# Stacks copied within SBUF, maxima and exponentials over four heads at a time, TensorE steps in chunks, new instruction orders

### Which function is being tuned?

```python
x = layernorm(x + attn0(x))    # 32 query heads of 8, 8 key heads, full softmax
x = layernorm(x + ffn0(x))     # 256 -> 768 -> 256, weights through float8, silu(gate) * up
x = layernorm(x + attn1(x))    # 16 query heads of 16, 8 key heads
x = layernorm(x + ffn1(x))     # 256 -> 688 -> 256, weights from a table of 16 values
# attn: softmax(q k^T / sqrt(dh)) v, then the output projection; everything in float32
```

### What was edited?

- The stacks are copied from QP and KP straight into QS and KS inside SBUF, one part at a time as soon as it is ready. The rows of a stack are reordered, padded to 62 in layer 0, and VectorE zeroes QS and KS0 and sets the rows of ones at the start.
- SC and MM become one buffer each, of 1,024 columns in two banks. A max step fills four heads' worth with four matmuls and VectorE reduces them in one instruction; a score step is two matmuls and one exponential. In layer 0 neighbouring matmuls take rows 0 on and 64 on in turn.
- The maxima are split into two bf16 parts by VectorE before they are turned, so that ScalarE has one copy and the DMA half as many writes.
- q, kv, wo, gu and pv are divided into chunks that can stand apart in TensorE's order, and all orders are rewritten.

```diff
 NPROD = len(Q_PART)
-STACK = tuple(NPROD * d for d in DH)
+STRIDE = (8, NPROD)
...
 PB_UNITS = 6
-NSC = 2
...
 FILL = ("q", "kv", "mt", "turn", "back", "wo", "tr", "gu", "down")
...
-        "kv.0@0 kv.1@1 q.0@2 q.1@0 q.2@2 kv.2@1 q.3@1 max.0.0 max.0.1 max.0.2 max.0.3 max.0.4 max.0.5 max.0.6 max.0.7 "
-        "max.0.8 max.0.9 max.0.10 max.0.11 max.0.12 max.0.13 max.0.14 max.0.15 max.0.16 mt.0.0@0 max.0.17 max.0.18 "
...
+        "kv.0.0@0 kv.0.1 q.0.0@1 q.0.1 kv.1.0@2 kv.1.1 q.1.0@0 q.1.1 q.2.0@1 q.2.1 max.0.0 max.0.1 kv.2.0@2 kv.2.1 "
+        "max.0.2 q.3.0@0 q.3.1 max.0.3 max.0.4 max.0.5 max.0.6 max.0.7 max.0.8 mt.0.0@1 max.0.9 max.0.10 score.0.0 "
+        "max.0.11 score.0.1 max.0.12 score.0.2 max.0.13 score.0.3 max.0.14 score.0.4 pv.0.0.0 pv.0.0.1 score.0.5 "
+        "max.0.15 pv.0.0.2 pv.0.0.3 score.0.6 max.1.0 mt.0.1@2 score.0.7 max.1.1 pv.0.1.0 score.0.8 max.1.2 pv.0.1.1 "
...
+def fill_of(step):
+
+    return step[:-1] if step[0] in CHUNKS else step
...
-        SC = [pb(f"SC{i}", [P, 2, S]) for i in range(NSC)]
-        MM = [pb(f"MM{i}", [P, 2, S]) for i in range(NMM)]
...
+        SC = pb("SC", [P, 4, S])
+        MM = pb("MM", [P, 4, S])
...
-        dq = nc.dram_tensor("dq", (JOBS, 3, D, S), BF16, kind="Internal").ap()
-        dk = nc.dram_tensor("dk", (JOBS, 3, P, S), BF16, kind="Internal").ap()
...
-                if kind == "q":
-                    j = step[1]
-                    sp.wait_ge(q_parts, j + 1)
-                    sp.dma_start(dq[j].rearrange("a (m p) s -> p a m s", p=P),
-                                 QP[:, :, :].rearrange("p a (m s) -> p a m s", m=2)).then_inc(dq_wr, 16)
-                elif kind == "qstack":
-                    j = step[1]
-                    sp.wait_ge(dq_wr, 16 * (j + 1))
+                if kind in ("qstack", "kstack"):
+                    _, j, part = step
+                    l = layer(j)
+                    sp.wait_ge(stacks_set, 1)
...
-                        for i, n in ((0, 3), (3, 2), (5, 1)):
-                            dh = DH[layer(j)]
-                            lo = 64 * half + dh * i
-                            src = dq[j, Q_PART[i]].rearrange("(f d o h) s -> f d o (h s)", f=halves(j), o=1, d=dh)
-                            sp.dma_start(QS[lo:lo + dh * n, j % NST, :, :].rearrange("p h s -> p (h s)"),
-                                         src[half].broadcast_to((dh, n, 16 * S))
-                                         ).then_inc(stack_in[j % NST], 16)
-                elif kind == "kv":
-                    j = step[1]
-                    dh = DH[layer(j)]
-                    nk = KV[layer(j)] * dh
-                    sp.wait_ge(k_parts, j + 1)
-                    sp.dma_start(dk[j, :, 0:nk, :].rearrange("a p s -> p a s"),
-                                 KP[0:nk, :, :]).then_inc(dk_wr, 16)
...
+                        sp.wait_ge(score_mm, unit0(j - NST + 1))
+                    if kind == "qstack":
+                        sp.wait_ge((q_hi, q_mid, q_parts)[part], j + 1)
+                        for n in range(NPROD):
+                            if Q_PART[n] == part:
+                                sp.dma_start(QS[n:16 * STRIDE[l]:STRIDE[l], j % NST, :, :],
+                                             QP[:, part, :]).then_inc(q_in[j % NST], 16)
+                    else:
+                        nk = KV[l] * DH[l]
+                        sp.wait_ge((k_hi, k_mid, k_parts)[part], j + 1)
+                        for n in range(NPROD):
+                            if K_PART[n] == part:
+                                sp.dma_start(keys(j)[n:16 * STRIDE[l]:STRIDE[l], j % NST, :, :],
+                                             KP[0:nk, part, :]).then_inc(k_in[j % NST], 16)
...
-                        for part in range(2):
-                            row = 64 * half + STACK[layer(j)] + part
-                            sp.dma_start(QS[row:row + 1, j % NST, w * p:w * p + w, :],
-                                         MP[w * half:w * half + w, n % 2, part, :]).then_inc(m_rows[n % 2], 16)
+
+                        row = 64 * half + STACK[layer(j)]
+                        sp.dma_start(QS[row:row + 2, j % NST, 8 * p:8 * p + 8, :],
+                                     MP[16 * half:16 * half + 16, n % 2, :]).then_inc(m_rows[n % 2], 16)
...
+                    unit, kt = unit0(j) + 2 * (v // 2), v % 2
...
+                    act.activation(PB[:, unit % PB_UNITS:unit % PB_UNITS + 2, kt, :, :],
+                                   SC[:, :, :].rearrange("p (f e) s -> p f e s", f=2), ACT.Exp,
                                    scale=DH[layer(j)] ** -0.5).then_inc(exp_done, 1)
...
+            dve.memset(QS[:, :, :, :], 0.0)
+            link(dve.memset(KS0[:, :, :, :], 0.0))
+            dve.wait_ge(const_pool, 1)
+
+            mrow = IDN[:, :].rearrange("p (f r) -> p f r", f=2)[:, :, STACK[0]:STACK[0] + 2]
+            link(dve.tensor_reduce(MROW[:, :], mrow, axis=AX.XY, op=ALU.add))
+            dve.tensor_scalar(IDB[:, :], IDN[:, :], 1.0, None, ALU.mult)
+            ks0 = KS0[:, :, :, :].rearrange("p n h s -> p (n h s)")
+            dve.tensor_scalar(ks0, ks0, MROW[:, 0:1], None, ALU.add).then_inc(stacks_set, 1)
...
+                        dve.wait_ge(m_split, 2 * (j - 1))
+                    m = unit0(j) + u
...
                     dve.wait_ge(max_mm, m + 1)
-                    dve.tensor_reduce(MX[:, j % 2, qt, col:col + 2], MM[m % NMM][:, :, :],
+                    dve.tensor_reduce(mx, MM[:, :, :].rearrange("p (f i) s -> p f i s", f=2),
                                       axis=AX.X, op=ALU.max).then_inc(max_red, 1)
...
+                    m, w = 2 * j + p, HEADS[layer(j)] // 2
+                    dve.wait_ge(max_red, unit0(j) + UNITS[layer(j)] // 2 * (p + 1))
+                    if m >= 2:
+                        dve.wait_ge(mt_ready, m - 1)
+
+                    mx = MX[:, j % 2, :, w * p:w * (p + 1)].rearrange("q t (f h) -> q t f h", h=8)
+                    hi, lo = (MS[:, m % 2, :, 0:halves(j), part, :] for part in range(2))
+                    dve.tensor_scalar(hi, mx, -1.0, None, ALU.mult).then_inc(m_hi, 1)
...
+                    dve.scalar_tensor_tensor(out=lo, in0=mx, scalar=-1.0, in1=hi, op0=ALU.mult,
+                                             op1=ALU.subtract).then_inc(m_split, 1)
...
                 elif kind == "max":
-                    _, j, v = step
-                    u, e = v // 2, v % 2
-                    if v == 0:
-                        pe.wait_ge(stack_in[j % NST], stack_count(j))
+                    _, j, u = step
+                    if u == 0:
+                        pe.wait_ge(q_in[j % NST], stack_count(j))
+                        pe.wait_ge(k_in[j % NST], stack_count(j))
                     r = STACK[layer(j)]
-                    m = 2 * unit0(j) + v
-                    if m >= NMM:
-                        pe.wait_ge(max_red, m - NMM + 1)
+                    m = unit0(j) + u
+                    if m >= 1:
+                        pe.wait_ge(max_red, m)
+
                     for i in range(2):
-                        if layer(j) == 0:
-                            g, qt, h = u // 2, u % 2, 2 * e + i
-                        else:
-                            g, qt, h = 2 * (u // 2) + e, u % 2, i
-                        lo, ks, qs = stacked(j, g)
-                        ins = pe.matmul(MM[m % NMM][:, i, :],
-                                        QS[lo:lo + r, j % NST, qs + h, qt * P:(qt + 1) * P],
-                                        keys(j)[lo:lo + r, j % NST, ks, :], start=True, stop=True)
+                        for f in range(2):
+                            if layer(j) == 0:
+                                g, qt, h = 2 * (u // 4) + f, u // 2 % 2, 2 * (u % 2) + i
+                            else:
+                                g, qt, h = 2 * (u // 2) + f, u % 2, i
+                            lo, ks, qs = stacked(j, g)
+                            ins = pe.matmul(MM[:, 2 * f + i, :],
+                                            QS[lo:lo + r, j % NST, qs + h, qt * P:(qt + 1) * P],
+                                            keys(j)[lo:lo + r, j % NST, ks, :], start=True, stop=True)
                     ins.then_inc(max_mm, 1)
...
                 elif kind == "score":
...
+                    n = unit0(j) + v
+                    if n >= 1:
+                        pe.wait_ge(exp_done, n)
+
+                    for f in range(2):
+                        if layer(j) == 0:
+                            g, h = 2 * (2 * (u // 4) + u % 2) + f, 2 * (u // 2 % 2)
+                        else:
+                            g, h = 2 * u + f, 0
+                        lo, ks, qs = stacked(j, g)
+                        ins = pe.matmul(SC[:, 2 * f:2 * f + 2, :],
+                                        keys(j)[lo:lo + r, j % NST, ks, kt * P:(kt + 1) * P],
```

(240 more changed lines are left out.)

60 lines of the change are left out of this document (24 added, 36 removed), and 248 rows, old and new, of the table ORDER.

### What did one profiled run look like?

How to read it: one execution, slowest core, us unless ns; L and a number is a source line. 1 busy time by engine, 2 the same in 40 slices (tenths; PEclk the granted TensorE clock), 3 DMA queues, 4 the chain that set the end, 5 groups by cost and what they waited for, 6 DMA issues and landing times.

```text
span 402.4 us, 7286 instructions
## 1 busy us (share of the span) xinstructions
PE 346.0 (86%) x2464; PEld 221.0 (55%) x2464; DVE 292.6 (73%) x585; ACT 224.1 (56%) x487; POOL 167.9 (42%) x247
## 2 busy tenths in 40 slices
PE   4954859889988988889899899799998999989993
PEld 3732113333443654545556555465767978659992
DVE  1396997898779888787877668878885788536461
ACT  2746106798956766177364757546764366752430
POOL 5567301601173707508342805626452422223553
PEclk9975555589888998898987979999999999999998
DMA  7744430341033100004400160002542610000000
GB/s 229 261 140 120 131 81 0 105 116 47 21 86 89 46 2 22 23 4 132 91 0 2 46 156 24 1 2 82 120 155 89 150 30 3 29 0 19 11 28 26
DMA packets 22532, 27.37 MB, mean 68 GB/s; under 512 B 3168, under 2 KB 20832, under 8 KB 21600
## 3 DMA queue, kind: packets, MB, share of 16 engines
q1 hardware_dynamic: 22352, 24.70, 22.4%
q10 hardware_dynamic: 144, 2.21, 1.4%
HBM read 19.12 MB, written 7.59 MB: 66 GB/s over the span
## 4 chain that ended last, share of the span: by engine, by line
PE 52%; DVE 18%; DMA 7%; issue 7%; ACT 7%; POOL 5%; SPq 3%; DVEq 0%; POOLq 0%; ACTq 0%
PE FB L1120 11%; PE MM L1010 7%; PE SC L1037 7%; PE FB L1130 6%; DVE MX L843 6%; PE FB L1092 5%; PE PV L1053 5%; ACT PB L731 4%; DVE LV L945 3%; PE FB L973 3%; DMA W<-dw 2%; PE FB L987 2%; PE FB L991 2%; DVE HF L903 2%; DVE AA L900 2%
## 5 line engine op out<-in xcount | busy, mean ns | idle before, releaser
L843 DVE TENSOR_REDUCE MX<-MM 128x2 f32<-128x512 f32 x192 | 124.8, 686 | 37.8 <-PE MM L1010 30.9
L731 ACT ACTIVATE PB<-SC 128x512 f32<-128x512 f32 x192 | 106.4, 595 | 33.8 <-PE SC L1037 32.0
L1010 PE MATMUL MM<-KS,QS 48*128 48x256 bf16 (+1 forms) x384 | 76.4, 305 | 10.4 <-DVE MX L843 9.7
L622 POOL TENSOR_TENSOR HL<-HF,HH 128x256 fp32r<-128x256 f32 (+1 forms) x48 | 36.0, 751 | 103.2 <-ACT HH L706 102.7
L1037 PE MATMUL SC<-QS,KS 50*128 50x512 bf16 (+1 forms) x192 | 68.7, 411 | 11.6 <-ACT PB L731 8.3
L640 POOL TENSOR_SCALAR LV<-LB,LD,LT 128x432 f32<-128x432 f32 x80 | 55.7, 708 | 23.5 <-ACT LB L775 22.9
L1010 PEld LDWEIGHTS MM<-KS,QS 48*128 48x128 bf16 (+1 forms) x384 | 29.3, 101 | 48.8 <-DVE MX L843 29.9
L1120 PE MATMUL FB<-XH,W 128*128 128x256 f32 x288 | 54.2, 297 | 1.4 <-DVEq L853 0.8
L1120 PEld LDWEIGHTS FB<-XH,W 128*128 128x128 f32 x288 | 41.7, 192 | 6.2 <-issue 3.3
L945 DVE COPY_PREDICATED LV<-LB,LV 128x432 f32<-128x432 uint8 x70 | 43.9, 689 | 1.7 <-DVE HF L903 1.2
L1053 PE MATMUL PV<-PB,VP 128*32 128x256 f32 x512 | 42.2, 486 | 0.2
(11 more groups left out here) (77 smaller groups left out, 483.2 us busy)
## 6 DMA issues: line engine op xcount, KB each, us to landing
dq<-QP SPq DMA_DIRECT2D x8, 384.0 KB, 2.9
IX<-in_idx SPq DMA_DIRECT2D x10, 216.0 KB, 3.0
dw<-LO SPq DMA_DIRECT2D x10, 216.0 KB, 1.9
W<-dw ACTq DMA_DIRECT2D x1, 2160.0 KB, 7.9
QS<-dq SPq DMA_DIRECT2D x8, 192.0 KB
QS<-dq SPq DMA_DIRECT2D x12, 128.0 KB
QS<-dq SPq DMA_DIRECT2D x4, 384.0 KB
XT<-in_xt SPq DMA_DIRECT2D x4, 256.0 KB, 2.7
```

Of the source, the lines that this page charges most:

```text
L622: pool.tensor_tensor(HL[0:r, i, :], HF[0:r, c % 2, :], HH[0:r, i, :].bitcast(F32), ALU.subtract).then_inc(h_parts, 1)
L731: act.activation(PB[:, unit % PB_UNITS, kt, :, :], SC[n % NSC][:, :, :], ACT.Exp, scale=DH[layer(j)] ** -0.5).then_inc(exp_done, 1)
L843: dve.tensor_reduce(MX[:, j % 2, qt, col:col + 2], MM[m % NMM][:, :, :], axis=AX.X, op=ALU.max).then_inc(max_red, 1)
L1010: ins = pe.matmul(MM[m % NMM][:, i, :], QS[lo:lo + r, j % NST, qs + h, qt * P:(qt + 1) * P], keys(j)[lo:lo + r, j % NST, ks, :], start=Tru ...
```

### What were the times without the change?

| | |
|---|---|
| time, two runs | 399.76 and 406.98 us, median 403.37 |
| profiled execution: time, span | 404.36 us, 402.4 us |
| mean granted TensorE clock | 0.878 |
| TensorE (PE) busy | 346.0 us, 86% |
| VectorE (DVE) busy | 292.6 us, 73% |
| ScalarE (ACT) busy | 224.1 us, 56% |
| GpSimd (POOL) busy | 167.9 us, 42% |
| DMA | 27.37 MB, 68 GB/s on average |

### What happened to the run time?

Run time went down by 4.3%.

| | before | after |
|---|---|---|
| time, median of runs | 406.32 us (10 runs, 399.76 to 412.49) | 385.17 us (11 runs, 381.96 to 388.27) |
| ratio to before, 95% interval | | 0.957 (0.952 to 0.962) |
| profiled execution, span | 402.4 us | 381.9 us |
| mean granted TensorE clock | 0.878 | 0.915 |
| PE busy / rest of the span | 346.0 / 56.4 us | 308.8 / 73.1 us |

The ratio compares fast runs alone, as the ten runs of before spread from 399.8 to 412.5 us: the four within 1.5% of its fastest have a median of 402.4 us, so 385.2 us is 17.2 us less than these and 21.1 us less than the median of all. The kernel is faster by 4.3%, close to the 386 us of the forecast. In the profiled executions, TensorE is busy 37.2 us less and idle 16.7 us more, and the difference, 20.5 us, is the change of the span.

What follows compares the result with a forecast made beforehand. From 40 us on TensorE was taken to bound the kernel, with VectorE close behind. The terms summed as 403 - 20 (overlap) - 4 (wider instructions) - 3 (start) + 10 (lost buffer) = 386 us, range 366 to 408.

Steps and rivals of the forecast that it cites:

- 20 us from the overlap of the row halves: Layer 0's maxima and scores, 102 us of TensorE: full overlap of neighbouring matmuls would halve them; 20 us counted off the end.
- 4 us from half as many, wider reductions and exponentials: Reductions and exponentials drop from 192 each to 96: 10 us of VectorE's and 14 of ScalarE's time, 4 us off the end.
- 3 us net at the start: Start: about 5 us of the stack's DRAM write and read vanish, new memsets hold VectorE; net 3 us less.
- 10 us against, for the lost second buffer: Max steps must wait for the whole previous reduction, and VectorE idles while four matmuls refill both banks; 10 us added.
- The steps cut into chunks were given no term of their own, as they only fill gaps: Chunked steps, said to only fill gaps and to be in the other terms; no separate size.
- The strongest way to slower: Halves do not overlap and half of 96 refills stand bare on VectorE's path: 415 us; slower by over 2% given 0.17.

### Why was the prediction right?

The forecast was 386 us in a range of 366 to 408, and faster by over 2% was given 0.66; 385.2 us were measured. The kernel before took 406.3 us at the median of all its runs and 402.4 us in those that the ratio compares (0.957, 0.952 to 0.962), so the gain is 17.2 us by these. **The main cause is that in layer 0 the matmuls of one max or score step now lie on two halves of TensorE's rows, and in two banks, and run together.** The 256 matmuls of the maxima keep TensorE busy 29.6 us in place of 54.2, the 128 of the scores 27.8 in place of 48.0. With all pairs put on one half and everything else kept, the new kernel took 411.1 us: 25.9 us lost, more than the whole gain. Four maxima matmuls then took 0.61 us and not 0.39, and TensorE was busy 353.0 us over the span, in place of 308.8 (346.0 before). The overlap pays only together with TensorE's new order: under the order of before it was there too, and the kernel took 420.2 us.

The Trainium skill, page "TensorE: Matmul & The Clock Gate", section "The mechanism", says that a weight load overlaps with running matmuls only if it is for other row groups. This trace points the same way: the weight loads of the four together last 0.11 us on two halves and 0.33 on one, and the four matmuls 0.39 and 0.61. It doesn't show whether the loads or the matmuls themselves set the longer time. The page "TensorEngine Tiling (Array Packing)", section "Gotcha 1: PSUM Pressure", adds that different row tiles can't write to one bank at the same time; in the kernel after the halves always wrote to two banks, and no run shows the other case.

Term by term:

- *20 us from the overlap of the row halves.* Right in kind, too small: 25.9 us by the run that took it away. Layer 0 has 64 max and 64 score steps, and a count of steps gives 64 x 0.22 + 64 x 0.21 = 27.5 us at the full clock. The clock isn't kept apart: its mean was 0.915 in the kernel after and 0.872 in that run, and the forecast had no term for it.
- *4 us from half as many, wider reductions and exponentials.* Right at the end: with the narrow ones put back the kernel took 389.6 us, 4.4 more, though the kernel before differed by up to 3.8 us between the sets of runs. The step behind it was too large: 10 and 14 us of VectorE's and ScalarE's time were forecast, and their busy time for this work fell by 7.8 us (124.8 to 117.0) and 8.4 us (106.4 to 98.0). The mean durations (1,219 ns where two took 2 x 686, 1,021 where two took 2 x 595) would give more, but the records of neighbouring narrow instructions overlap.
- *3 us net at the start.* Mis-sized. The first maxima started at 23.8 us in place of 39.6. With the stacks of job 0 alone sent through DRAM, all three parts awaited, they started at 31.3, and the kernel took 393.8 us: 8.6 us for this part alone. The earlier start needs the new orders as well: with the orders of before and the direct copies the first maxima started at 40.1 us. The forecast took 5 us off for the transfers and left the order out. The memsets took 6.5 us and didn't hold up the stacks: VectorE's first fill step started 0.04 us after ScalarE had its input ready.
- *10 us against, for the lost second buffer.* It was not run alone, since a second pair of banks would have to be taken from other steps. What can be seen: TensorE's wait before the max steps rose from 9.7 to 26.5 us over the span, and its total idle time from 56.4 to 73.1 us. The three gains above come to 25.9 + 4.4 + 8.6 = 38.9 us and the kernel gained 17.2, so some 22 us went back, for the single buffer and whatever else changed. This is an estimate that holds if the parts add, and the next point shows that they don't quite: they depend on the order. By it the term was about as much too small as the gains were.
- *The steps cut into chunks were given no term of their own, as they only fill gaps.* This step of the reasoning was wrong. With the 48 steps that stood divided made whole again, and nothing else changed, the kernel took 408.5 us, 23.3 more and no faster than before (ratio 1.010). With one buffer, a step between two refills that outlasts a reduction (1.2 us) or an exponential (1.0) leaves VectorE or ScalarE without work: a whole pv step of 32 matmuls held TensorE 1.9 us at the 2.4 GHz level and 3.6 at the 1.2 GHz level. VectorE's wait for the max matmuls rose from 21.8 to 32.6 us, and ScalarE's wait for pv, which must free PB, from 2.6 to 8.7. TensorE's wait for the exponentials rose from 10.9 to 24.3 us, and its idle time from 73.1 to 94.9. How much of this comes from the steps being whole, and how much from most of their work standing later, wasn't tested. With all the orders of before, chunks together, the new code took 420.2 us, 4.6% slower than the kernel before.

So the direction and the main mechanism were right, and that the number came within 1 us is luck. By the estimate above two errors cancelled: the gains were counted 12 us too low (27 us against 38.9), and what went back about 12 us too low as well (10 against some 22). The strongest way to slower was named as "no overlap" at 415 us, and the run without overlap took 411.1. The other way to slower, a TensorE order too coarse for one buffer, was not seen, and was as near (408.5 us).

The Trainium skill, page "TensorEngine Tiling (Array Packing)", section "PSUM Bottleneck", warns that after tiling has sped TensorE up fourfold, emptying PSUM may become the limit. With two halves one stretch of this trace goes that way: between 80 and 120 us TensorE was busy 36.3 us and VectorE 32.5 before, and 31.4 and 33.0 after. Between 160 and 280 us TensorE stayed the busier of the two in the kernel after, 106.9 us against 101.6.

### What carries over to other kernels?

- Where the contraction uses at most 64 rows, put neighbours on the two halves of the rows, in different banks and inside one step without a semaphore between them. Alternation across separate steps left the union of the maxima at 50.8 of 54.2 us; inside one step it fell to 29.6.
- When two buffers become one wide one, count how long TensorE stays away between refills, and divide its other steps into pieces that don't outlast the consumer's instruction (here 1.07 us for half a pv step, against a reduction of 1.2). Judge such parts together: each of overlap and division, taken away alone, cost the whole gain.
- Where one queue issues in a fixed order, look at what it waits for in front of small urgent transfers: the detour through DRAM cost 8.6 us in one job, and 44.5 us in all eight, where TensorE's wait for the rows of maxima grew from 5.9 to 23.3 us.

### What did the runs show that was not expected?

With each step on one half of the rows, TensorE was busier and got a lower clock. Windows of that run:

```profile
80.00:90.00 10.00, 9.67 (x47) 3.42 (x44) 7.38 (x12) 5.08 (x6) 1.91 (x3) 0.52 0.07 21
...
110.00:120.00 10.00, 9.12 (x34) 3.09 (x33) 5.24 (x9) 3.64 (x5) 0.67 (x1) 0.50 0.07 20
```

The kernel after in the same stretches:

```profile
80.00:90.00 10.00, 6.75 (x68) 2.45 (x68) 9.01 (x16) 4.79 (x7) 4.46 (x6) 0.91 0.30 87
...
110.00:120.00 10.00, 8.84 (x90) 5.92 (x88) 8.91 (x17) 7.31 (x15) 7.15 (x11) 1.00 0.15 48
```

Between 110 and 120 us it stood at the 1.2 GHz level with TensorE busy 9.1 of 10 us, where the kernel after had 2.4 GHz at 8.8. The work in the two stretches isn't the same, since the kernels are shifted, and a low clock itself stretches busy time, so what set the clock stays open; so does how much of the 25.9 us is owed to it. Between 60 and 120 us the mean clock was 0.61 in that run, 0.82 in the kernel after and 0.76 in the kernel before. The second unexpected thing is the start: with the stacks of job 0 sent through DRAM, 7.5 us of delay at the first maxima came out as 8.6 us at the end, 360 us later.
